# A two-layer vision tower: order of the second layer's normalised tiles around its choice, and the wait of POOL's first low part

**Trace summary.** How to read it: one execution, slowest core, us unless ns; L and a number is a source line. 1 busy time by engine, 2 the same in 40 slices (tenths; PEclk the granted TensorE clock), 3 DMA queues, 4 the chain that set the end, 5 groups by cost and what they waited for, 6 DMA issues and landing times.

```text
span 222.1 us, 4280 instructions
## 1 busy us (share of the span) xinstructions
PE 201.3 (91%) x1499; PEld 155.3 (70%) x1505; DVE 157.1 (71%) x363; ACT 132.0 (59%) x233; POOL 78.4 (35%) x76
## 2 busy tenths in 40 slices
PE   7797999998647999999999999999999897689993
PEld 3256686866646888788888888888888562379973
DVE  4377573587898679978777777777786849984323
ACT  5157657887646589676767676767664233454520
POOL 0005981025246010854444444443433303470000
PEclk9999999999999999999999999999999999999999
DMA  5999505866780000061413141511110000000003
GB/s 174 315 358 263 245 0 122 174 134 128 160 215 24 3 0 0 10 189 56 135 46 146 51 138 43 146 44 53 38 58 0 0 3 1 0 3 0 0 0 94
DMA packets 28065, 19.83 MB, mean 89 GB/s; under 512 B 23696, under 2 KB 25040, under 8 KB 27920
## 3 DMA queue, kind: packets, MB, share of 16 engines
q1 hardware_dynamic: 28048, 19.61, 31.7%
HBM read 15.90 MB, written 3.70 MB: 88 GB/s over the span
## 4 chain that ended last, share of the span: by engine, by line
PE 72%; DVE 14%; DMA 5%; ACT 3%; issue 2%; POOL 2%; SPq 1%; DVEq 0%; ACTq 0%
PE banks L609 18%; PE banks L610 17%; PE banks L611 17%; PE banks L950 3%; PE banks L719 3%; DMA x_in<-x_cols 3%; PE banks L633 3%; DMA rel_sb<-rel_dram 2%; PE banks L972 2%; PE banks L770 2%; PE banks L617 2%; DVE xn L1071 1%; DVE onehot L1328 1%; DVE stats L1057 1%; PE banks L623 1%
## 5 line engine op out<-in xcount | busy, mean ns | idle before, releaser
L510 ACT ACTIVATE banks<-banks,b 128x512 f32<-128x512 f32 x64 | 40.3, 662 | 16.4 <-PE banks L611 13.9
L1173 DVE TENSOR_TENSOR hid_lo<-banks,hid_hi 128x512 fp32r<-128x512 f32 x64 | 40.9, 681 | 0.0
L1182 DVE CAST hid_hi<-banks 128x512 fp32r<-128x512 f32 x32 | 21.9, 686 | 14.3 <-ACT banks L510 14.3
L325 POOL TENSOR_TENSOR w_lo<-raw,w_hi 128x1024 fp32r<-128x1024 f32 x8 | 19.2, 2400 | 24.8 <-ACT w_hi L521 23.9
L343 POOL TENSOR_TENSOR acc<-acc,scaled 128x512 f32<-128x512 f32 x15 | 19.5, 1297 | 18.4 <-DVE scaled L1222 18.2
L609 PE MATMUL banks<-xt_hi,w_hi 128*128 128x512 f32 x64 | 25.8, 403 | 0.0
L611 PE MATMUL banks<-xt_hi,w_lo 128*128 128x512 f32 x64 | 25.4, 397 | 0.0
L610 PE MATMUL banks<-xt_lo,w_hi 128*128 128x512 f32 x64 | 25.4, 397 | 0.0
L610 PE MATMUL banks<-hid_lo,w_hi 128*128 128x512 f32 x64 | 25.2, 394 | 0.0
L609 PE MATMUL banks<-hid_hi,w_hi 128*128 128x512 f32 x64 | 25.1, 393 | 0.0
L611 PE MATMUL banks<-hid_hi,w_lo 128*128 128x512 f32 x64 | 24.9, 389 | 0.0
(11 more groups left out here) (201 smaller groups left out, 417.6 us busy)
## 6 DMA issues: line engine op xcount, KB each, us to landing
raw<-moe SPq DMA_DIRECT2D x8, 512.0 KB, 5.2
comb_bc<-comb_dram SPq DMA_DIRECT2D x8, 512.0 KB, 4.2
m<-moe SPq DMA_DIRECT2D x1, 2060.0 KB, 8.7
rel_dram<-pos_sb SPq DMA_DIRECT2D x8, 256.0 KB, 3.4
rel_sb<-rel_dram SPq DMA_DIRECT2D x16, 128.0 KB, 3.7
x_in<-x_cols SPq DMA_DIRECT2D x2, 512.0 KB, 6.6
rel_dram<-pads SPq DMA_DIRECT2D x4, 256.0 KB, 6.8
qw<-qkv_w SPq DMA_DIRECT2D x1, 768.0 KB, 9.0
```

The lines of the kernel that those rows point to most:

```text
L325: pool.tensor_tensor(w_lo[j][:], raw[j][:], w_hi[j][:].bitcast(F32), ALU.subtract)\
L510: act.activation(bank[ft][:], bank[ft][:], ACT.Silu, bias=b1[j][:, ft:ft + 1]).then_inc(S["silu"], 1)
L1173: dve.tensor_tensor(hid_lo[:, c, ft], bank[ft][:], hid_hi[:, c, ft].bitcast(F32), ALU.subtract)\
L1182: dve.tensor_copy(hid_hi[:, c, 2 * pair + 1], bank[2 * pair + 1][:]).then_inc(S["h_hi"], 1)
```

**Timings so far.**

| | us |
|---|---|
| median of 3 runs | 223.07 |
| lowest and highest | 223.03, 223.34 |
| the profiled execution's own time | 224.9 |
| its span in the profile | 222.1 |
| PE busy | 201.3 |
| DVE (VectorE) busy | 157.1 |
| ACT (ScalarE) busy | 132.0 |
| POOL (GpSimd) busy | 78.4 |

**Computes.**

```python
h = h + _L1_attn_ref(_layernorm(h, axis=-1))
h = h + _L1_ffn_ref(_layernorm(h, axis=-1), L1_ffn_Wg, L1_ffn_W1, L1_ffn_b1, L1_ffn_W2, L1_ffn_b2)

def _L1_ffn_ref(x, Wg, W1, b1, W2, b2):
    ...
    k = min(max(int(l * C / e), 1), l)
    S = jax.nn.softmax(x @ Wg, axis=-1)
    St = jnp.swapaxes(S, 1, 2)
    G, I = jax.lax.top_k(St, k)
    ex = jnp.take_along_axis(x[:, None], I[..., None], axis=2)
    ...
```

**Change tried.** POOL's first low part waited for the choice's third step (the product); it now waits until all eight tiles of the fourth normalisation are written (the counter `ln_out` counts tiles of all four). On VectorE the two tiles of the second half that were normalised ahead of the choice's sum move behind its product, so one tile stands ahead of the sum and four behind the product.

```diff
@@ -378,7 +378,7 @@
                 tiles = slice(c * TH, (c + 1) * TH)
                 pool.wait_ge(S["xn_hi"], c + 1)
                 if c == 0:
-                    pool.wait_ge(S["choice"], 3)
+                    pool.wait_ge(S["ln_out"], 4 * NT)
                 else:
                     pool.wait_ge(S["top"], 1)
                 pool.tensor_tensor(xn_lo[:, tiles], xn[:, tiles], xn_hi[:, tiles].bitcast(F32), ALU.subtract)\
@@ -1294,12 +1294,11 @@
             dve.wait_ge(S["ln_rstd"], 8)
             dve.tensor_tensor(choice[:, 0], choice[:, 3], bc(rstd[:, 3]), ALU.mult).then_inc(S["choice"], 1)
             norm_apply(3, 0, h3_tile, slice(3, TH))
-            norm_apply(3, 1, h3_tile, slice(0, 2))
             dve.wait_ge(S["choice"], 2)
             link(dve.reduce_sum(crow[:, 1], choice[:, 1], AX.X))
             link(dve.reciprocal(crow[:, 2], crow[:, 1]))
             dve.tensor_tensor(choice[:, 2], choice[:, 1], bc(crow[:, 2]), ALU.mult).then_inc(S["choice"], 1)
-            norm_apply(3, 1, h3_tile, slice(2, TH))
+            norm_apply(3, 1, h3_tile)
```

**Effect.** Change in run time: -0.34%.

| | before | changed |
|---|---|---|
| median of 20 runs each, us | 223.37 | 222.70 |
| lowest and highest, us | 222.71, 224.85 | 222.05, 223.62 |
| span of the profiled execution, us | 222.1 | 219.9 |
| from the scaled choice to the first MAX8, us | 3.03 | 2.20 |
| from the first MAX8 to the last addition, us | 28.20 | 28.19 |

The ratio of changed to before is 0.9966, 95% interval 0.9952 to 0.998: by this ratio the changed kernel is faster by 0.76 us of 223.37, between 0.45 and 1.07. The two medians are 0.67 us apart.

A forecast was written before the change was run, and what follows sets the result against it. VectorE alone was taken to set the end, PE and ScalarE waiting. The earlier sum and the stall's removal together start MAX8 0.73 us sooner; what follows shifts whole: 223.07 - 0.72 = 222.35 us, range 222.1 to 222.75.

The forecast's parts named there:

- The time: Whole kernel: 223.07 - 0.72 = 222.35 us, range 222.1 to 222.75; faster 0.84, same 0.09, slower 0.07.
- The tile shut out by POOL: VectorE behind the choice's product: one tile takes 1318 ns, median 341, shut out until POOL's low part ends at 190.43.
- The earlier sum: Choice's sum on VectorE: with one tile ahead instead of three it starts near 188.00, 0.31 us earlier, likewise product and transpose.
- the stall: VectorE behind the product: two tiles take 1.57 us, MAX8 waits until 190.43; after the change no tile can meet POOL.
- The four tiles: VectorE behind the product: four tiles start near 188.63, about 0.255 us apart, end at 189.74; MAX8 starts near 189.70.
- The way to slower: POOL's 1.27 us beside MAX8s and replacements shuts one out; second MAX8 waits until about 191.1, time about 223.6; slower 0.07.

**Why the prediction was right in time and direction, and one of its pieces was not worth what it said.**

The main cause: POOL's first low part no longer runs beside VectorE's tiles, so the tile of 1318 ns is one of 340 again, and MAX8 starts 0.83 us sooner after the scaled choice. This stretch, from VectorE's scaling of the choice to the first MAX8, took 2.20 us instead of 3.03. With POOL's new wait alone, and the tiles in the old order, it took 2.31: 0.72 of the 0.83 come from the wait.

- *The time.* 222.35 us were forecast from a median of 223.07, a gain of 0.72 (the prediction's own working up to MAX8 gives 0.73). Measured were 222.70 from 223.37 in the larger set of runs, ratio 0.9966 (0.9952 to 0.998), a gain of 0.76 us with an interval of 0.45 to 1.07. The profile shows 0.83 in the stretch, and nothing gained or lost from MAX8 to the last addition (28.19 us against 28.20). The gain was well forecast. That 222.70 also lies inside the forecast range, 0.05 below its upper end, is in part luck, as the kernel before came out 0.30 higher than the median from which the range was reckoned.

- *The tile shut out by POOL.* The prediction read this from one coincidence: the long tile ends with POOL's part. Two runs showed it. With the new order and POOL's old wait the long tile is back (1321 ns beside POOL's 1.27 us). With a POOL operation of 2.39 us on unrelated weights put at the same place, the tile lasted 2376 ns. It is POOL's operation, whatever its buffer, that the tile waits out: in these two traces and in that of the kernel before, the tile starts up to 0.1 us after POOL's operation starts, and ends 0.08 to 0.09 us after it ends.
  The Trainium skill has this in "SBUF — State Buffer", section "Who interferes with whom": VectorE's tensor-with-scalar operation can run in a mode that takes a pair of ports it shares with GpSimd (POOL), whoever starts first keeps the pair for the whole instruction, and the other is blocked rather than slowed. The traces agree for these operations, with the tiles of 1318, 1321 and 2376 ns beside the median of 336 to 341; that it is this pair of ports, no run here shows. Beside POOL's small operation on 128x4 elements, told below, no tile was held up.

- *The earlier sum as a piece of its own.* This is the step that failed. The prediction named two pieces of the path that move: the choice's sum, 0.31 us earlier because two tiles no longer stand ahead of it, and the stall. The sum did start earlier, by 0.37 us (0.91 to 0.54 behind the scaled choice). But moving the tiles alone brought no gain: with POOL's old wait the stretch was 3.20, longer by 0.17, because the tiles moved out of the sum's way queue behind the stalled one. With the stall gone, the order is worth 2.31 - 2.20 = 0.11 us. With the old order and the new wait MAX8 waits for the copied choice (in that trace the copy ends at 188.46 and MAX8 starts at 188.49). In the changed kernel the copy ends at 187.98 and MAX8 waits for the fourth tile until 188.26, so 0.28 us of the earlier choice are left unused.
  The trace of the kernel before held this already. Without the stall and in the old order, two tiles from 188.94 end near 189.54 (0.255 + 0.34 later), and the copied choice is there at 189.68, so MAX8 could start near 189.70. That is the very time that the prediction gave to both pieces together. The total came out because the prediction added it up to MAX8's start, and not piece by piece.

- *The four tiles.* The prediction put the four tiles behind the product at about 0.255 us apart, and so MAX8 1.22 us behind the product's start; it was 188.26 - 187.09 = 1.17. The sum followed the exponential within 0.03 us where 0.08 had been allowed. These two make the stretch shorter by 0.10 than the forecast 2.30.

- *The way to slower.* The prediction's strongest way to slower, near 223.6 us, was that POOL's part, moved beside the MAX8s and replacements, would shut one of these out. It now lies there (188.49 to 189.76), and none is shut out: a replacement takes 0.20 us and the two pairs of MAX8s 0.34 (only its end beside POOL) and 0.33, as without POOL beside them in the kernel before (0.20, 0.34 and 0.34). The Trainium skill, "VectorE: DVE Perf Modes", section "Two Vector instructions with no wait between them", lists the load of the match values and the replacement as two instructions with one input each. The trace agrees: each replacement of 0.20 us stands behind a load of 0.07 us of its own. That the single input is why none was held up, no run here shows.

**What to carry to other kernels.**

Where one instruction of a repeated group is several times its neighbours' length and ends with an instruction of another engine, look at what that engine ran, whatever buffer it touched; here the remedy was a later start of work that nobody waited for. Two moves of one change should not be summed as separate gains: ask for each what holds the next step once the other is done, and test them apart. A longer wait in front of a matrix stage can come with more than its own length: in one profiled execution here the stretch ahead grew by 0.17 us and the rest by 1.02. So read the granted clock behind such a wait too.

**What the runs showed of the hardware.**

A POOL operation does not always shut the tiles out. In the changed kernel POOL's operation for the reciprocal deviations, on 128x4 elements, is recorded from 184.87 to 185.95, and three tiles started within it (185.06 to 185.91) at no more than 340 ns each. The 128x512 and 128x1024 subtractions held a tile up to their end. What makes the difference, no run here shows.

PE's wait in front of the slots' transpose and the granted clock in the gather behind it, in the five profiled executions: with POOL's new wait alone 0.85 us and 1.00, in the changed kernel 1.08 and 1.00, in the kernel before 1.56 and 1.00. With the new order and POOL's old wait it was 2.07 us and 0.56, and the way from MAX8 to the last addition took 1.02 us more, though the stretch itself was longer by 0.17 only. With the 2.39 us POOL operation put in it was 3.12 us and 0.57, and 1.00 us more. That the longer wait brought the lower clock is argued from these five and not shown. Nor does it come each time: three of the five executions with that added operation had a mean clock of 1.000 over their whole length. In the changed kernel this mean lay below 1.000 in 14 of 20 executions, in the kernel before in 8 of 23. Where it fell is seen in the profiled ones alone, and in the changed kernel's it was between 50 and 70 us (0.91), far ahead of the change. So whether the change makes a fall in the gather rarer stays open.
